# Sort of edges by target block: four bf16 pieces per edge in place of six, with the fields of the edge coded in significand and exponent

**Profiler page.** The page is one execution under the profiler, slowest core; times in us unless marked ns, Lnnn a source line. Parts: engine busy times, 40 slices in busy tenths (PEclk is TensorE's granted clock), DMA queues, the critical chain, the costliest instruction groups (busy, mean ns, idle before and its releaser), DMA issues. The chain is left out here.

```text
span 4318.2 us, 76666 instructions
## 1 busy us (share of the span) xinstructions
PE 3251.3 (75%) x20540; PEld 2559.5 (59%) x20541; DVE 2762.7 (64%) x7400; ACT 1576.2 (37%) x4972; POOL 2670.9 (62%) x2429
## 2 busy tenths in 40 slices
PE   5887875757666767677557777777777589999995
PEld 4555654734444444444346666666666479999985
DVE  7999997846555655555545555555555665555576
ACT  2777773411111111111003333333333255555542
POOL 1888886256666666666666666666666236666663
PEclk8888887578888888888868888888888789999998
DMA  4322223543333333333334444444444412222367
GB/s 158 46 28 28 26 28 50 174 123 113 111 107 109 112 110 109 111 108 109 100 92 130 131 126 130 126 130 131 129 131 125 153 42 70 70 70 70 120 228 260
DMA packets 292327, 466.67 MB, mean 108 GB/s; under 512 B 96008, under 2 KB 197901, under 8 KB 292240
## 3 DMA queue, kind: packets, MB, share of 16 engines
q0 software_dynamic: 139776, 272.98, 24.4%
q1 hardware_dynamic: 140127, 183.95, 12.9%
q10 hardware_dynamic: 12338, 8.71, 0.6%
HBM read 361.91 MB, written 104.56 MB: 108 GB/s over the span
## 5 line engine op out<-in xcount | busy, mean ns | idle before, releaser
L1712 POOL DMA_INDIRECT rows<-table,idx x1664 | 1589.1, 955 | 912.0 <-issue 500.8
L2014 DVE TENSOR_TENSOR acc<-acc,ps_seg 128x256 f32 x1664 | 696.5, 419 | 941.7 <-remote 775.5
L2179 PE MATMUL ps_seg<-rows,pick 128*128 128x256 f32 x3328 | 1004.1, 432 | 384.1 <-DVE acc L2014 302.5
L2179 PEld LDWEIGHTS ps_seg<-rows,pick 128*128 128x128 f32 x3328 | 668.9, 215 | 561.9 <-issue 466.8
L860 POOL DMA_INDIRECT records<-sort_rec,sort_addr x280 | 531.6, 1899 | 181.3 <-issue 91.0
L1856 DVE TENSOR_SCALAR pick<-iota_row,loc,ewt 128x128 f32<-128x128 f32 x1680 | 527.9, 363 | 12.8 <-remote 4.3
L2632 POOL DMA_INDIRECT y_rows<-arena,spot x204 | 294.5, 1443 | 210.5 <-issue 58.3
L2774 PE MATMUL ps_h<-arena,up_now 128*128 128x128 f32 x3264 | 401.6, 276 | 5.0 <-issue 3.1
L2774 PEld LDWEIGHTS ps_h<-arena,up_now 128*128 128x128 f32 x3264 | 382.5, 193 | 8.6 <-issue 8.4
L2758 PE MATMUL ps_y<-down_now,arena 128*128 128x256 f32 x1632 | 386.9, 380 | 0.0
L1058 PE MATMUL ps_out<-acc 128*128 128x240 bf16 x1568 | 267.1, 350 | 120.0 <-DVE acc L979 119.9
(11 more groups left out here) (403 smaller groups left out, 4926.4 us busy)
## 6 DMA issues: line engine op xcount, KB each, us to landing
rows<-table,idx POOLq DMA_INDIRECT x1664
acc<-y_rows SPq DMA_DIRECT2D x20, 896.0 KB
x_early<-in_x SPq DMA_DIRECT2D x118, 128.0 KB
xn<-in_x SPq DMA_DIRECT2D x100, 128.0 KB
xT_dram<-xT SPq DMA_DIRECT2D x98, 128.0 KB
xn<-xT_dram SPq DMA_DIRECT2D x49, 256.0 KB
skip<-in_x SPq DMA_DIRECT2D x98, 128.0 KB
x_rows<-acc SPq DMA_DIRECT2D x49, 256.0 KB
```

The source lines that it names most:

```text
L1712: pool.indirect_dma_start(out=rows[:, t, :], out_offset=None, in_=k.table, in_offset=bass.IndirectOffsetOnAxis(idx[:, h, t:t + 1], 0)).the ...
L2014: dve.tensor_tensor(here, here, sums(u), ALU.add).then_inc(added[u], 1)
L2179: last = pe.matmul(sums(t), pick[:, h, t, :], rows[:, t, :], start=True, stop=True)
```

**Old kernel.**

| what | value |
|---|---|
| time, median of 3 runs | 4321.81 us (4317.38 to 4322.55) |
| profiled execution: its time, its span | 4319.94 us, 4318.2 us |
| busy, share of the span | PE 75%, PEld 59%, DVE 64%, ACT 37%, POOL 62% |
| stretch 300 to 500 us (within the sort): busy us of 200 | PE 160.09, PEld 118.86, DVE 194.04, ACT 155.54, POOL 169.99; granted PE clock 0.82 |
| the scatters of the sort (L860) | first at 105.65 us, last at 727.05 us, 280 in all |

**Computes.**

```python
# N = 12500 nodes, D = 256, E = 200000 edges; src = row, dst = col
xn  = _layernorm(x)
deg  = segment_sum(ew_sl, row_sl, N)            # ew_sl: the edge weights, and 1 for each self-loop
dinv = where(deg > 0, rsqrt(deg), 0)
norm = dinv[row_sl] * ew_sl * dinv[col_sl]
msgs = (xn @ W)[col_sl] * norm[:, None]
h7   = segment_sum(msgs, row_sl, N) + b
out  = relu(h7 @ W1 + b1) @ W2 + b2
x    = x + out + linear_attention_mix(xn)
x    = x + mixture_of_experts(_layernorm(x))
```

**Change tried.** Each edge becomes four bf16 values. The first carries the target's 14 bits with bit 14 set, as a bf16 bit pattern; the second carries the source row (7 bits) and the last seven bits of the weight in the same way; the third and fourth are the rounded weight (its last seven bits cleared) and what is left of it. In the sort the `valued` products have four pieces in place of six. A record's first word is now the two bf16 patterns side by side (a copy out of PSUM), and its second is the sum of two pieces. After the two halves of the records are added, the stage behind the sort takes the seven bits out of the first word and puts them into the weight. The masks and shifts that read the row are changed to its new place.

```diff
--- before.py
+++ after.py
@@ -56,7 +56,10 @@
 EARLY_CHUNK, EARLY_CHUNKS = 4, 5
 GROUPS_OUT = -(-(LOT * P + BLOCKS * 2 * (GRANULE - 1)) // (GRANULE * P))
 SLOTS_OUT = GROUPS_OUT * GRANULE
-PIECES = 6
+PIECES = 4
+ROW_AT = 16
+ROUND_BITS = 7
+assert DST_BITS <= 14 and BLOCKS < P - 1 and P == 128
 SAME = 8192.0
 GROUP_MASK = 7 << GRANULE_BITS
 assert GROUPS_OUT <= 8
@@ -277,7 +280,8 @@
         src, dst, block_i, tmp_i = (lent(EDGE_COLS, I32) for _ in range(4))
         ew = lent(EDGE_COLS)
         zero = lent(TILES)
-        rest, rest2 = src.bitcast(F32), block_i.bitcast(F32)
+        short_ew, rest = tmp_i.bitcast(F32), block_i.bitcast(F32)
+        ew_bits = ew.bitcast(I32)
         gcn_W = sb("gcn_W", [P, DC, D])
         gcn_W1 = sb("gcn_W1", [P, DC, D])
         gcn_b = sb("gcn_b", [P, DC])
@@ -423,12 +427,15 @@
                                           heads_q[c * HEADS_PER_CHUNK + h, 0:1, :].rearrange("o e -> e o")
                                           ).then_inc(small_in, 16)
 
-                for v, of in enumerate((tmp_i, block_i, tmp_i, ew, rest, rest2)):
-                    if v == 3:
-                        act.wait_ge(ew_in, 16)
-                    else:
-                        act.wait_ge(piece_done, v + 1 if v < 3 else v)
-                    act.activation(s.pieces[:, v, :], of, ACT.Copy).then_inc(piece_cast, 1)
+                low_half = lambda words: words.bitcast(BF16).rearrange("p (n two) -> p n two", two=2)[:, :, 0]
+                act.wait_ge(piece_done, 1)
+                act.activation(s.pieces[:, 0, :], low_half(tmp_i), ACT.Copy).then_inc(piece_cast, 1)
+                act.wait_ge(piece_done, 4)
+                act.activation(s.pieces[:, 1, :], low_half(src), ACT.Copy).then_inc(piece_cast, 1)
+                act.wait_ge(piece_done, 5)
+                act.activation(s.pieces[:, 2, :], short_ew, ACT.Copy).then_inc(piece_cast, 1)
+                act.wait_ge(piece_done, 6)
+                act.activation(s.pieces[:, 3, :], rest, ACT.Copy).then_inc(piece_cast, 1)
 
                 act.wait_ge(hist_done, LOTS // 2)
                 for g in range(HIST_BANKS):
@@ -580,31 +587,35 @@
                 dve.tensor_copy(s.block2, block_i.unsqueeze(2).to_broadcast([P, EDGE_COLS, 2])).then_inc(split_done, 1)
                 two_lots_of(3)
                 two_lots_of(4)
-                dve.tensor_scalar(tmp_i, src, P - 1, 14, ALU.bitwise_and, ALU.logical_shift_left).then_inc(piece_done, 1)
                 two_lots_of(5)
                 two_lots_of(6)
                 dve.wait_ge(dst_in, 16)
-                dve.tensor_scalar(block_i, dst, (P - 1) << 7, None, ALU.bitwise_and).then_inc(piece_done, 1)
+                dve.tensor_scalar(tmp_i, dst, 1 << DST_BITS, None, ALU.bitwise_or).then_inc(piece_done, 1)
                 two_lots_of(7)
                 two_lots_of(8)
-                dve.wait_ge(piece_cast, 1)
-                dve.tensor_scalar(tmp_i, dst, P - 1, None, ALU.bitwise_and).then_inc(piece_done, 1)
+                dve.wait_ge(ew_in, 16)
+                dve.tensor_scalar(block_i, ew_bits, (1 << ROUND_BITS) - 1, 64, ALU.bitwise_and, ALU.bitwise_xor).then_inc(piece_done, 1)
+                dve.wait_ge(piece_done, 1)
+                dve.tensor_scalar(dst, src, P - 1, 64 << 7, ALU.bitwise_and, ALU.bitwise_or).then_inc(piece_done, 1)
                 two_lots_of(9)
                 two_lots_of(10)
                 two_lots_of(11)
+                dve.wait_ge(piece_done, 3)
+                dve.scalar_tensor_tensor(out=src, in0=block_i, scalar=float(P), in1=dst, op0=ALU.mult,
+                                         op1=ALU.add).then_inc(piece_done, 1)
                 numbers()
                 two_lots_of(12)
                 two_lots_of(13)
                 rows_before()
                 two_lots_of(14)
                 two_lots_of(15)
-                dve.wait_ge(piece_cast, 4)
-                dve.tensor_tensor(rest, ew, s.pieces[:, 3, :], ALU.subtract).then_inc(piece_done, 1)
+                dve.wait_ge(piece_cast, 1)
+                dve.tensor_scalar(tmp_i, ew_bits, -(1 << ROUND_BITS), None, ALU.bitwise_and).then_inc(piece_done, 1)
                 two_lots_of(16)
                 two_lots_of(17)
                 two_lots_of(18)
-                dve.wait_ge(piece_cast, 5)
-                dve.tensor_tensor(rest2, rest, s.pieces[:, 4, :], ALU.subtract).then_inc(piece_done, 1)
+                dve.wait_ge(piece_cast, 3)
+                dve.tensor_tensor(rest, short_ew, s.pieces[:, 2, :], ALU.subtract).then_inc(piece_done, 1)
                 two_lots_of(19)
                 two_lots_of(20)
                 two_lots_of(21)
@@ -853,7 +864,7 @@
             @block.gpsimd
             def _(pool):
                 def body(n, h, i, left):
-                    pool.wait_ge(rec_done, n + 1 + ONE)
+                    pool.wait_ge(rec_done, 2 * (n + 1) + TWO)
                     pool.wait_ge(addr_done, n + 1)
                     pool.sem_inc(held, 1)
                     for g in range(GROUPS_OUT):
@@ -937,7 +948,7 @@
                 dve.sem_inc(picked, PICK_CREDIT)
                 dve.sem_inc(q_done, ONE)
                 dve.sem_inc(valued_done, VALUED_CREDIT)
-                dve.sem_inc(rec_done, ONE)
+                dve.sem_inc(rec_done, TWO)
                 dve.sem_inc(shifted, ONE)
 
                 def positions(n):
@@ -992,7 +1003,9 @@
                     dve.wait_ge(shifted, n + 1 + ONE)
                     dve.tensor_tensor(addr[:, h, :], moved[:, :], s.granule_col, ALU.add).then_inc(addr_done, 1)
                     dve.wait_ge(out_done, n + 1)
-                    dve.tensor_reduce(rec[:, h, :, :], OUT.rearrange("p (w j) s -> p s w j", w=2), AX.X,
+                    dve.tensor_copy(rec[:, h, :, :].bitcast(BF16)[:, :, 0:2],
+                                    OUT[:, 0:2, :].rearrange("p j s -> p s j")).then_inc(rec_done, 1)
+                    dve.tensor_reduce(rec[:, h, :, 1], OUT[:, 2:, :].rearrange("p j s -> p s j"), AX.X,
                                       ALU.add).then_inc(rec_done, 1)
 
                 for h in range(2):
@@ -1050,7 +1063,7 @@
 
                 def compact(n, h):
                     pe.wait_ge(lane_done, n + 1)
-                    pe.wait_ge(rec_done, n + ONE)
+                    pe.wait_ge(rec_done, 2 * n + TWO)
                     for c in range(LOT):
                         side, at = c // SIDE, c % SIDE
                         if at == 0:
@@ -1138,6 +1151,7 @@
         ps_d = k.ps("ps_rows_degT", [P, 512], ctx)
         DEG = [ps_T[r][:, 0:BLOCKS] for r in range(2)]
 
+        low_bits_done, whole = k.sem("rows_low_bits_done"), k.sem("rows_whole")
         step_made, places_ready, tiles_begun = k.sem("step_made"), k.sem("places_ready"), k.sem("tiles_begun")
         places_out, places_in = k.sem("places_out"), k.sem("places_in")
         recs_in = [k.sem(f"rows_recs_in{g}") for g in range(len(range(0, TRIPS, 4)))]
@@ -1254,7 +1268,7 @@
                 for n, (w, g) in enumerate(turns):
                     act.wait_ge(turned, n + 1)
                     to = k.recs[:, g * P:span(g).stop * P, w]
-                    act.activation(to if w == 0 else to.bitcast(F32), ps_T[n % 2][:, 0:P * len(span(g))],
+                    act.activation(to.bitcast(F32), ps_T[n % 2][:, 0:P * len(span(g))],
                                    ACT.Identity).then_inc(unturned, 1)
                 act.wait_ge(unturned, len(turns))
                 piece(0, ew)
@@ -1341,6 +1355,13 @@
                     dve.wait_ge(recs_in[n], 32)
                     dve.tensor_tensor(by_tile[0][:, part, :], by_tile[0][:, part, :], by_tile[1][:, part, :],
                                       ALU.add).then_inc(joined, 1)
+                    words = by_tile[0][:, part, :].bitcast(I32).rearrange("p g (l w) -> p g l w", w=2)
+                    low_bits = by_tile[1][:, part, 0:P].bitcast(I32)
+                    dve.wait_ge(joined, n + 1)
+                    dve.tensor_scalar(low_bits, words[:, :, :, 0], ROW_AT + 7, (1 << ROUND_BITS) - 1, ALU.logical_shift_right,
+                                      ALU.bitwise_and).then_inc(low_bits_done, 1)
+                    dve.wait_ge(low_bits_done, n + 1)
+                    dve.tensor_tensor(words[:, :, :, 1], words[:, :, :, 1], low_bits, ALU.bitwise_or).then_inc(whole, 1)
                 dve.wait_ge(tiles_begun, STEP_TILES)
                 dve.tensor_scalar(places_i[:, :], tiles_in[:, :], float(D), -float(D), ALU.mult, ALU.add).then_inc(places_ready, 1)
 
@@ -1348,9 +1369,9 @@
                     part = slice(g * P, span(g).stop * P)
                     if w == 0:
                         dve.wait_ge(unturned, n + 1)
-                        dve.tensor_scalar(high_i[:, part], k.recs[:, part, 0], DST_BITS + 5, None,
-                                          ALU.logical_shift_right).then_inc(loc_done, 1)
```

(12 more changed lines are left out.)

**Forecast.** The prediction took the sort to be bound by GpSimd and VectorE, both full and coupled. It summed 4322 - 22 (sort) + 1 (setup) + 4 (behind the sort) to about 4305 us, between 4284 and 4325 in 8 cases of 10.

**After the run.** New time over old: 1.0108, so slower.

The changed kernel takes 4364.62 us (median of 6 runs, 4359.25 to 4370.38) against 4317.02 us before: ratio 1.0108, 95% interval 1.0095 to 1.0121. It is slower by 47.6 us.

The account below looks back on a forecast made before the run.

Parts of the forecast that it names:

- VectorE saves 1.27 us per lot and needs about 9.9 us: In the sort, two products per lot each lose about 0.63 of 1.91 us, leaving VectorE about 9.9 us per lot.
- GpSimd cannot follow, and VectorE comes to wait for its buffers: In the sort, five undelayed scatters need 9.3 us and some are delayed; once GpSimd lags a lot, VectorE waits.
- A scatter inside a fast bf16 instruction is held until the instruction ends: In the sort, a scatter takes 1.55 us with VectorE idle, 3.23 us if started 0.2 us into such an instruction.
- 1.5 us of delay remain per lot where there were 1.8: In the sort, scatter delay of 1.5 us per lot, from 1.8 to 1.9; lots about 10.75 us, 22 us gained.
- The way to the other side: In the sort, more scatters fall into bf16 instructions: GpSimd 11.3 us per lot, 4335 us; slower by over 0.2%: 0.12.
- Given back: 1 us in the setup, 4 us behind the sort: One more VectorE pass over 1568 columns in setup, 1 us; eight added passes behind the sort with waits, 4 us.
- Less work for TensorE and ScalarE gives nothing: In the sort, the reduced work of these two engines was claimed to gain no time.

**Why the prediction was wrong.**

The main cause: in each of the 56 lots of the sort GpSimd issues five scatters, and a scatter that is issued while VectorE runs one of its fast bf16 instructions starts only when that instruction ends. Before the change two of the five were delayed, 1.8 us per lot, and a third started 0.09 us ahead of such an instruction and escaped. Shorter products moved that instruction forward: now three are delayed, 2.74 us per lot. GpSimd needs 12.0 us per lot where it needed 11.05 and VectorE 11.15, and VectorE waits for it, 98.7 us in all. The sort became 42.0 us longer, of 45.9 us lost by the time the next stage spreads the tile numbers. With the products (and ScalarE's copies of the pieces) brought back to their old width, and the rest of the change kept, the sort took 621.25 us against 621.40 before, and the kernel 7.4 us more than before in place of 47.6.

- **VectorE saves 1.27 us per lot and needs about 9.9 us.** Right in the length of the lot, and a tenth too high in the saving. A product fell from 1906 to 1324 ns, 1.16 us for the two of a lot, and with one scatter per lot left out the lot was 9.9 to 10.0 us and the kernel 67 us faster than before.
- **GpSimd cannot follow, and VectorE comes to wait for its buffers.** Right. VectorE waited 50 times for the landing of scatters, where it had not before.
- **A scatter inside a fast bf16 instruction is held until the instruction ends.** Right: a scatter issued at 407.58 us took 3.08 us, 1.55 us of them after an instruction had ended at 409.1 us, and all 161 delayed scatters of the sort ended 1.55 us after such an end, to within 0.14 us.
- **1.5 us of delay remain per lot where there were 1.8.** This is the step that failed. The prediction gave this term without a working; it comes to a delay that shrinks as VectorE's time in such instructions does. But the delay does not follow that share. It is the sum, over five issue times, of what is left of the instruction that each falls into, and it measured 2.74 us in a lot. Over the sort 161 scatters were delayed, by 145.9 us, where before it was 110, by 97.6 us. The forecast of 10.75 us per lot and 22 us gained became 12.0 us and 42 us lost.
- **The way to the other side** was named with the right mechanism, a lot bound by GpSimd because more scatters fall into such instructions, but at 11.3 us per lot, 4335 us and a chance of 0.12 for any loss over 0.2%. The trace of before was nearly enough to step through one lot. With the products at 1.24 us from the start of one to the start of the next in place of 1.83 (read from the trace after; 1.20 by the saving that the prediction had), everything else as in the trace of before, a scatter issued every 1.855 us and held by the rule, and VectorE held until the scatters of two lots before have landed, the lot comes out at 12.07 us by estimate, and with the old products at 11.13 us. The prediction did not do this.
- **Given back: 1 us in the setup, 4 us behind the sort.** Near: 0.6 and 3.4 us.
- **Less work for TensorE and ScalarE gives nothing.** Right for TensorE: its idle time before the moving matmuls rose from 120.0 to 203.2 us over the sort, and with the products wide again and TensorE still moving four pieces the sort took 621.25 us, as before the change. No run tested ScalarE's part alone.

Two more runs show that the position and not the amount of VectorE's work counts. With one of its one-hot instructions cut into two halves of 0.86 us, the elements the same, the sort took 573.5 us and the kernel was 44.1 us faster than before, where the prediction had hoped for 17 from the change alone. With a reduce of 0.65 us, whose result nobody reads, added to every lot, the sort took 610.4 us and the kernel was 6.4 us faster than before.

The Trainium skill, "SBUF — State Buffer", section "SBUF: two separate sides", states that VectorE and GpSimd share a pair of SBUF ports as an exclusive lock, which a VectorE instruction takes in a two-port mode, or with two SBUF inputs against a GpSimd instruction that reads SBUF, and that the loser blocks for the whole instruction and does not get a share. The delays here agree: what counts is the end of the instruction, to 0.14 us, and the bf16 instructions that delay are all of two SBUF inputs. No run here parts the two inputs from the speed of bf16. The Trainium skill, "SBUF — State Buffer", section "A bandwidth-pool intuition that's wrong (but worth ruling out)", sets the lock against a model of proportional slowdown. The prediction had the hold of a single scatter right, and yet let the sum of a lot shrink as a share would. In one direction the traces differ from a symmetric lock: a bf16 instruction of VectorE that started 0.09 us after a scatter ran its usual 1.58 us, so VectorE was not seen to be held by a scatter of 1.55 us.

What stays open: why the lot with the added reduce was 11.0 us and not the 10.6 to 10.8 that stepping gave; why the one with the cut instruction was 10.3 us and not 10.0; and 4.2 us by which the long stages behind ran shorter in the profiled execution.

**What to carry to other kernels.**

Where GpSimd issues indirect DMAs beside bf16 VectorE instructions and both are nearly full, do not price a change by busy time or shares. Lay one period of both timelines side by side, and for each issue ask which VectorE instruction it falls into and how long that one still runs; shortening an instruction can move the next one onto an issue. Cutting a long VectorE instruction in two gives GpSimd a place to enter: here one such cut was worth about 92 us on top of the change (44.1 us gained where 47.6 had been lost, on two chips).

**What the runs showed of the hardware.**

- An indirect scatter of GpSimd takes 1.55 us, with 0.30 us to the next. Whether it is delayed goes by what VectorE runs at its issue: issued 0.09 us before a bf16 instruction of 1.58 us it took 1.55 us, issued 0.50 us after the start of one it took 2.50 us. Over the sort of the kernel before and of the changed one, all 271 delayed scatters were issued inside such an instruction. Issued in the last 0.1 us of one, as 55 were in the kernel before, they went free; of two issued 0.03 to 0.04 us after the start of one, one went free and one was held.
- A held scatter gets in between two bf16 instructions that follow each other at once (in the changed kernel between the one-hots of the lane and those of the slot at 409.15 us, and between the two products). That is why two halves cost less than one whole: a scatter issued 0.49 us into the first half took 1.79 us.
- VectorE's reduces out of PSUM did not hold a scatter: in the kernel before, one issued at 123.81 us, inside three of them that ran from 123.55 to 125.16 us, took 1.55 us.
- The landing of a lot's last scatter was seen 1.4 us after its end on GpSimd (405.42 to 406.84 us), and with two buffers for the records that time, too, lies in VectorE's wait in the changed kernel.
